# Attention rows transposed uncentred with column means taken from wqkv once, the null value products on VectorE, and new step orders

**Trace summary.** How to read it: one execution, slowest core, us unless ns; L and a number is a source line. 1 busy time by engine, 2 the same in 40 slices (tenths; PEclk the granted TensorE clock), 3 DMA queues, 4 the chain that set the end, 5 groups by cost and what they waited for, 6 DMA issues and landing times.

```text
span 297.8 us, 5928 instructions; the slowest of 8 cores (295.5 to 297.8 us)
## 1 busy us (share of the span) xinstructions
PE 262.1 (88%) x1992; PEld 225.5 (76%) x1992; DVE 216.9 (73%) x776; ACT 195.3 (66%) x397; POOL 146.4 (49%) x189
## 2 busy tenths in 40 slices
PE   2399698878899879989999999978989599999995
PEld 1399588557566669789999999937556388999995
DVE  3799776589734467788878778967986549888672
ACT  2586798675574459588758768418658637689572
POOL 2033087831899406043657996333314406556752
PEclk9999779675555599999999999977556759999998
DMA  7889980000000000000599960000000000000000
GB/s 150 192 168 196 339 142 15 1 1 2 0 3 0 0 2 1 2 0 1 85 136 137 136 77 3 0 0 2 2 0 2 1 0 2 1 2 1 2 19 20
DMA packets 15711, 13.75 MB, mean 46 GB/s; under 512 B 1904, under 2 KB 13632, under 8 KB 15680
## 3 DMA queue, kind: packets, MB, share of 16 engines
q1 hardware_dynamic: 15680, 13.36, 25.6%
HBM read 12.04 MB, written 1.31 MB: 45 GB/s over the span
## 4 chain that ended last, share of the span: by engine, by line
PE 64%; DVE 10%; ACT 6%; SPq 6%; issue 4%; POOL 4%; DMA 4%; DVEq 0%; ACTq 0%; POOLq 0%
PE s_banks L232 7%; PE s_banks L262 6%; PE s_banks L534 6%; PE s_banks L234 6%; PE s_banks L233 6%; PE s_banks L256 6%; PE s_banks L257 6%; DMA ffn_down_raw<-in_down 4%; PE s_banks L590 3%; PE s_banks L541 3%; DVE s_junk L765 2%; PE s_banks L242 2%; SPq L1010 2%; PE s_banks L552 2%; PE s_banks L562 2%
## 5 line engine op out<-in xcount | busy, mean ns | idle before, releaser
L363 POOL TENSOR_TENSOR s_h_lo<-s_h,s_h_hi 128x512 fp32r<-128x512 f32 x56 | 75.5, 1357 | 79.5 <-ACT s_h L345 76.1
L340 ACT ACTIVATE s_h_hi<-s_scaled 128x512 fp32r<-128x512 f32 x96 | 59.7, 630 | 20.4 <-DVE s_scaled L391 12.7
L391 DVE SCALAR_TENSOR_TENSOR s_scaled<-s_banks,b,s_wb 128x256 f32<-128x256 f32 x128 | 54.1, 476 | 11.9 <-PE s_banks L234 11.1
L232 PE MATMUL s_banks<-s_x_hi,ffn_up_hi 128*128 128x256 f32 x192 | 58.6, 305 | 4.7 <-DVE ffn_up_lo L1025 4.1
L233 PE MATMUL s_banks<-s_x_lo,ffn_up_hi 128*128 128x256 f32 x192 | 56.0, 292 | 0.0
L234 PE MATMUL s_banks<-s_x_hi,ffn_up_lo 128*128 128x256 f32 x192 | 56.0, 291 | 0.0
L256 PE MATMUL s_banks<-s_h_hi,ffn_down_hi 128*128 128x256 f32 x192 | 50.6, 287 | 0.0
L257 PE MATMUL s_banks<-s_h_hi,ffn_down_lo 128*128 128x256 f32 x192 | 49.4, 281 | 0.0
L345 ACT ACTIVATE s_h<-s_scaled 128x512 f32<-128x512 f32 x76 | 47.2, 622 | 0.0
L232 PEld LDWEIGHTS s_banks<-s_x_hi,ffn_up_hi 128*128 128x128 f32 x192 | 38.6, 201 | 6.8 <-issue 4.9
L262 PE MATMUL s_banks<-s_h_lo,ffn_down_hi 128*128 128x256 f32 x192 | 39.0, 286 | 3.0 <-DVE s_h_lo L401 2.9
(11 more groups left out here) (162 smaller groups left out, 518.3 us busy)
## 6 DMA issues: line engine op xcount, KB each, us to landing
ffn_up_raw<-in_up SPq DMA_DIRECT2D x4, 512.0 KB, 12.0
ffn_down_raw<-in_down SPq DMA_DIRECT2D x4, 512.0 KB, 12.3
table_k<-curves_dram SPq DMA_DIRECT2D x16, 128.0 KB, 6.9
table_q<-curves_dram SPq DMA_DIRECT2D x16, 128.0 KB, 9.8
ffn_up_raw<-in_up SPq DMA_DIRECT2D x4, 256.0 KB, 7.2
ffn_down_raw<-in_down SPq DMA_DIRECT2D x4, 256.0 KB, 8.2
curves_dram<-s_curves SPq DMA_DIRECT2D x4, 256.0 KB, 14.5
wqkv<-in_wqkv SPq DMA_DIRECT2D x2, 192.0 KB, 3.5
```

The costliest lines, as they stand in the source:

```text
L232: mm(u, f.up_hi[:, k, :], m.x_hi[:, :], start=True, stop=False)
L340: nc.scalar.activation(m.h_hi[:, j % NH, :], m.scaled[:, j % NS, :], rounded).then_inc(s.hi_full, 1)
L363: nc.gpsimd.tensor_tensor(m.h_lo[:, j % NH, :], m.h[:, j % NH, :], m.h_hi[:, j % NH, :].bitcast(fp32), ALU.subtract).then_inc(s.lo_pool, 1)
L391: i = v.scalar_tensor_tensor(out=m.scaled[:, j % NS, k * T:(k + 1) * T], in0=s.ps[:, j % NU, k * T:(k + 1) * T], scalar=f.b1[:, 2 * j + k: ...
```

**Timings so far.**

| | before |
|---|---|
| measured time, median of 3 runs | 299.09 us (298.99 to 300.18) |
| the profiled execution: time of its slowest core, which is its span | 297.8 us (core 1; all cores 295.5 to 297.8) |
| busy: PE, PEld, DVE, ACT, POOL | 262.1, 225.5, 216.9, 195.3, 146.4 us |
| share of the chain that ended last | PE 64%, DVE 10%, ACT 6%, SPq 6%, issue 4%, POOL 4%, DMA 4% |
| granted TensorE clock, 0 to 30 us, 60 to 110 us, 110 to 180 us | 1.00, 0.58 to 0.59, 1.00 |
| granted TensorE clock, 180 to 205 us, 205 to 235 us, 260 to 298 us | 0.91, 0.61, 0.98 |

**Task.**

```python
def _layernorm(x, axis=-1, eps=1e-05):
    m = jnp.mean(x, axis=axis, keepdims=True)
    v = jnp.var(x, axis=axis, keepdims=True)
    return (x - m) / jnp.sqrt(v + eps)

# _L0_attn: 16 heads; half of each head's q and k is turned by rope; every head also has one
# constant "null" key and value that each row may attend to
vn = jnp.broadcast_to(v_null.reshape(1, 1, H, v_hd).transpose(0, 2, 1, 3), (b, H, 1, v_hd))
v_full = jnp.concatenate([vn, v], axis=2)
...
probs = jax.nn.softmax(scores, axis=-1).astype(v.dtype)
out = jnp.einsum('bhqk,bhkd->bhqd', probs, v_full)

# _L1_attn: 16 heads, causal, with a bias by relative position
qkv = (x @ qkv_w.T + qkv_b).reshape(B, T, 3, H, D)

x = x + 0.5 * _L0_ffn_ref(_layernorm(x, axis=-1), ...)
x = x + _L0_attn_ref(_layernorm(x, axis=-1), ...)
x = x + 0.5 * _L0_ffn_ref(_layernorm(x, axis=-1), ...)
x = x + 0.5 * _L1_ffn_ref(_layernorm(x, axis=-1), ...)
x = x + _L1_attn_ref(_layernorm(x, axis=-1), ...)
x = x + 0.5 * _L1_ffn_ref(_layernorm(x, axis=-1), ...)
```

**Change tried.**

- After the loads, TensorE multiplies a 128 x 128 matrix whose entries are all 1/128 with each of the two wqkv matrices, and VectorE subtracts the result, the column means, from them. With such weights a row's mean has no part in the product, so in attn0 and attn1 the rows are transposed as they are, without `xn`: VectorE makes no subtraction there, and TensorE waits for the rows instead of for the centred rows. The ffn stages are as before.
- The means are put in the bank that stream 1's first `down` takes, which now waits for both subtractions.
- The product of null value and null probability (128 x 256) moves from GpSimd to VectorE, behind ScalarE's exponential of the null scores.
- Several semaphores of attention become steps of the stream's `link` (an increment, and a wait for it).
- All four strings of TURNS are rewritten.

```diff
 TURNS = {
     "vector": (
-        "004003333333330333303121000200021000331000201001111111111011010011100010010001100000000001101111111111111111"
+        "003043333033333301130230003002030001231002020101111111011101110101000010100010010000000011011111111111011111"
...
     "tensor": (
-        "000000000000120000000000001001000001000101110111111111111011111111111111101000010000000010010011100001010011"
+        "000000000002000001000000000021021000011000110111110111111011111111111111111010000100000000100110000110010101"
...
@@ norm_dve
     i.then_inc(s.stats_ready, 1)
+    if STAGES[n].startswith("attn"):
+        return
     yield
     dve.wait_ge(s.stats_ready, n + 1)
@@ norm_pe
-    pe.wait_ge(s.xn_ready, n + 1)
+    if STAGES[n].startswith("ffn"):
+        pe.wait_ge(s.xn_ready, centred_rows(n))
+        rows = s.norm.xn
+    else:
+        pe.wait_ge(s.x_done, n)
+        rows = s.x
     for t in range(ST):
-        i = nc.tensor.transpose(s.ps[:, 0, t * P:(t + 1) * P], s.norm.xn[:, t, :], g.ident[:, :])
+        i = nc.tensor.transpose(s.ps[:, 0, t * P:(t + 1) * P], rows[:, t, :], g.ident[:, :])
@@ ffn_pe, down
-            pe.wait_ge(g.curve_step, 3)
+            pe.wait_ge(g.centred, 2)
@@ attn_pool
-            if pair == NULLS_AFTER:
-
-                yield
-                pool.wait_ge(s.for_pool, 1)
-                v.tensor_tensor(w.nulls[:, :, :, :],
...
@@ attn_dve
-        dve.wait_ge(s.top_ready, 2)
         v.tensor_tensor(w.null_d[:, :], w.null_s[:, :], w.top[:, :, :].rearrange("p t h -> p (t h)"), ALU.subtract).then_inc(s.null_in, 1)
+        yield
+        dve.wait_ge(s.act_copied, 1)
+        link(v.tensor_tensor(w.nulls[:, :, :, :],
+                             f.v_null[:, :].rearrange("p (h d) -> p h d", d=HD).unsqueeze(1).broadcast_to([P, ST, H, HD]),
+                             w.null_p[:, :].rearrange("p (t h) -> p t h", h=H).unsqueeze(3).broadcast_to([P, ST, H, HD]), ALU.mult))
@@ vector, prepare
-                dve.wait_ge(load_attn, FOR_ATTN)
+                dve.wait_ge(column_means, 1)
+                v.tensor_tensor(a0.wqkv[:, :], a0.wqkv[:, :], far_bank[:, 0:3 * D], ALU.subtract).then_inc(centred, 1)
+                yield
+                dve.wait_ge(column_means, 2)
+                v.tensor_tensor(a1.wqkv[:, :], a1.wqkv[:, :], far_bank[:, 0:3 * D], ALU.subtract).then_inc(centred, 1)
+                dve.wait_ge(centred, 2)
                 v.tensor_scalar(a0.wqkv[:, 0:D], a0.wqkv[:, 0:D], float(HD // 2) ** -0.5, None, ALU.mult)
@@ vector, constants
+                v.memset(g.averaging[:, :], 1.0 / D)
@@ tensor, prepare
+                for n, weights in enumerate((a0.wqkv, a1.wqkv)):
+                    yield
+                    if n == 0:
+                        pe.wait_ge(load_attn, FOR_ATTN)
+                        pe.wait_ge(curve_step, 3)
+                    else:
+                        pe.wait_ge(centred, n)
+                    nc.tensor.matmul(far_bank[:, 0:3 * D], g.averaging[:, :], weights[:, :], start=True, stop=True).then_inc(column_means, 1)
```

More of the change, by code:

```diff
@@ L41 @@
 PAIRS = H // 2
-NULLS_AFTER = 5
 VALUES_LAG = 4
@@ L90 @@
     "vector": (
-        "004003333333330333303121000200021000331000201001111111111011010011100010010001100000000001101111111111111111"
-        "100000010011100000010001000100101110011101110101100001101001000110000111101001000111000110101111001001100100"
-        "110001110001100000010101101011101110011111110011101111110001100010000110001000100101001001111010010110111101"
-        "111111111"),
+        "003043333033333301130230003002030001231002020101111111011101110101000010100010010000000011011111111111011111"
@@ L95 @@
+        "110000001001011000001000100010010111001110111010011000110010100101000101101100100011001110101111000010110010"
+        "110001100101000000011110110010101110111111010110111001110101100100001100010010100100011111100111100011110111"
+        "01111101"),
     "scalar": (
-        "002222020220200000100000130300031011131101111111011131010000013133111111000000000000000000100111011111110111"
-        "111101101001000010000000100001101110111011111010111000010000010000100001010011010001100101101111011100110000"
@@ L98 @@
-        "111111111111110111100000000000000000000010010111111111110111111111101010000100000001000000101010001001110011"
-        "10010111101111111111111111"),
+        "202202022000200020010000310003103101111011311101131111001000011111111000000000003000000001011110111111011111"
+        "110110130001030001000000010001101110111011111010101010010000010000100010110101000100010101110011111001100010"
+        "111111111111110110110000000000000000000000110111110111111111111101111010000100000001000010011010110001011101"
@@ L100 @@
+        "11101001111111010111111101"),
     "gpsimd": (
-        "001000212110000021221111100200002020022121211221111010100011100010000201020011100101001111111111000001111100"
-        "1000000001010111111111"),
+        "010000221100010022112111100002220000211112221101121200001110001000022001001110001010111111111100000111011001"
+        "00001010101011111011"),
     "tensor": (
-        "000000000000120000000000001001000001000101110111111111111011111111111111101000010000000010010011100001010011"
@@ new lines @@
+        "011000000101100010111100011101110011110110111110110110101001010000100000000000010010000010010001111111001111"
+        "111101110101100110101110011000100000000010000100001000010100010111001010100110001100001010100010111011011111"
+        "111110111100001111110000111111100011111110010100010000010111010010101101000110011110010101110011101101111111"
+        "101101100110001000100000000000001001001000000000100100111110011011111110101100011111111100011111101111100110"
+        "1111110111110101101"),
@@ L129, in scale_later, with centred_rows @@
     return STAGES[n] != "ffn1"
+def centred_rows(n):
+    return sum(kind.startswith("ffn") for kind in STAGES[:n + 1])
 def norm_dve(nc, dve, s, n):
@@ L469 @@
 ATTN_SEMS = ("proj_psum proj_copied rotary_step qkv_ready hi_staged lo_staged slots_clear stage_ready null_prod null_score "
-             "kq_psum kq_copied s1_full s1_read top_ready slot_step slots_ready max_psum q2_ready s2_full s2_biased p_raw "
-             "from_pool pv_done o_copied ob_psum null_in for_pool fin_step rows_biased att_ready aT_psum aT_ready out_psum")
+             "kq_psum kq_copied s1_full s1_read slots_ready max_psum q2_ready s2_full s2_biased p_raw "
+             "from_pool pv_done o_copied ob_psum null_in act_copied rows_biased att_ready aT_psum aT_ready out_psum")
 HALF_HEADS = H // 2
@@ L480, in bank_read @@
 def bank_read(s, h):
-    return (s.for_pool, 1 + routed(h)) if h in ROUTED else (s.s2_biased, h + 1 - routed(h))
+    return (s.act_copied, 1 + routed(h)) if h in ROUTED else (s.s2_biased, h + 1 - routed(h))
 def biased_ready(s, h):
@@ L626, in copy_scores @@
             act.wait_ge(s.p_raw, H * b + h - NB + 1)
-        nc.scalar.copy(w.biased[:, h % NB, :], s.ps[:, BANK[h], 0:HC]).then_inc(s.for_pool, 1)
+        nc.scalar.copy(w.biased[:, h % NB, :], s.ps[:, BANK[h], 0:HC]).then_inc(s.act_copied, 1)
     yield from norm_act(nc, act, s, n)
@@ L682, in attn_act @@
             act.wait_ge(s.null_in, 1)
-            nc.scalar.activation(w.null_p[:, :], w.null_d[:, :], ACT.Exp).then_inc(s.for_pool, 1)
+            nc.scalar.activation(w.null_p[:, :], w.null_d[:, :], ACT.Exp).then_inc(s.act_copied, 1)
     yield
@@ L716, in attn_pool @@
         yield
-        pool.wait_ge(s.xn_ready, n + 1)
+        pool.wait_ge(s.xT_psum, n + 1)
         v.tensor_tensor(s.x[:, :, :], s.x[:, :, :], f.bo[:, :].unsqueeze(1).broadcast_to([P, ST, D]), ALU.add).then_inc(s.rows_biased, 1)
@@ L738, in attn_pool @@
             keep(pair)
-            if pair == NULLS_AFTER:
-                yield
-                pool.wait_ge(s.for_pool, 1)
-                v.tensor_tensor(w.nulls[:, :, :, :],
-                                f.v_null[:, :].rearrange("p (h d) -> p h d", d=HD).unsqueeze(1).broadcast_to([P, ST, H, HD]),
-                                w.null_p[:, :].rearrange("p (t h) -> p t h", h=H).unsqueeze(3).broadcast_to([P, ST, H, HD]),
-                                ALU.mult)
     else:
@@ L751, in attn_pool @@
                 pool.wait_ge(g.load_tables, 16 * 4 * P // COPIES)
-            pool.wait_ge(s.for_pool, 1 + routed(h))
+            pool.wait_ge(s.act_copied, 1 + routed(h))
             at = w.biased[:, h % NB, :]
@@ L755, in attn_pool, with attn_dve @@
             v.tensor_tensor(at[:, T:HC], at[:, T:HC], f.bias_k(h, P), ALU.add).then_inc(s.from_pool, 1)
-def attn_dve(nc, dve, s, g, f, n, b):
+def attn_dve(nc, dve, s, g, f, link, n, b):
     w, v = s.attn, nc.vector
@@ L778, in place_maxima @@
             nulls = w.null_s[:, :].rearrange("p (t h) -> p t h", h=H)[:, :, here]
[L779 to L782, removed]
+            link(v.tensor_tensor(w.top[:, :, here], w.top[:, :, here], nulls, ALU.max))
```

(15 more changed lines are left out.)

**Predicted.** TensorE was taken to bound the kernel, busy 262.1 of 297.8 us. The terms -1.3 - 0.3 - 0.5 - 0.2 + 0.3 - 0.5 = -2.5 us took 299.1 to 296.6 us, range 293.6 to 299.4 us.

**Outcome.** New time over old: 0.9953, so close to no change.

| | before | after |
|---|---|---|
| measured time, median of 17 runs | 299.09 us | 298.20 us |
| ratio to the kernel before | 1 | 0.9953 (95% interval 0.9936 to 0.9971), that is -1.4 us (-1.9 to -0.9) |
| profiled execution: span of the slowest core | 297.8 us | 296.0 us (core 3) |
| the same execution: fastest core, mean of the eight | 295.5, 296.6 us | 291.3, 293.2 us |
| mean granted clock over the cores | 0.855 | 0.877 |

In two of the changed kernel's 17 runs (313.8 and 314.6 us) one half of the cores had a granted clock of 0.75 to 0.78 instead of about 0.88; the median counts them, the ratio leaves them out.

What follows compares the result with a forecast made beforehand.

Steps and rivals of the forecast that it cites:

- a loss of 0.3 us where weights arrive: Between 20 and 33 us: two added products and two VectorE subtractions fall where TensorE idles for weights; about 0.3 us remains.
- the strongest way to be slower: First 40 us: averaging ahead of attention loads, or subtractions ahead of stream 0's feed-forward, stalls every engine; near 301 us (slower: 0.12).
- 1.3 us from the shorter chain in attn1 of stream 1: Opening of attn1, stream 1: transposing the rows as they are lets TensorE start about 1.3 us sooner, on the path.
- 0.3 us from the same chain in attn0 of stream 0: Opening of attn0, stream 0: TensorE idled only 0.37 us and ScalarE fetches the result at 40.83 us; perhaps 0.3 us won.
- 0.5 us from the two other openings and four pairs of subtractions less: Other two attention openings, covered by the other stream: shorter chains and fewer subtractions may be worth 0.5 us together.
- 0.5 us from the new orders: The rewritten engine orders fit the shortened chains and may close another 0.5 us.
- 0.2 us from freeing GpSimd: Null products in attention: moving them off GpSimd frees it while it is seldom waited for, some 0.2 us.

**Why the prediction's range held and its terms did not.**

I forecast 296.6 us, 2.5 us faster, in a range of 293.6 to 299.4 us. The measured ratio of 0.9953 is 1.4 us faster, with a median of 298.2 us. Direction and range held. The sum behind them did not: the main loss was missing, and the largest gain stood in it with a fraction of its size. That the two errors pull in opposite directions, and so left the total in the range, is luck.

**The main cause of the outcome.** Two effects of opposite sign. The change without its new opening is worth 3.3 us: with only the first steps of VectorE's and ScalarE's orders put back, the kernel took 0.9891 of the time before. The new opening, in which the first steps of stream 0 stand behind steps that wait for the first weight load, gives 1.9 us of that away (0.9953 less 0.9891). Put into the kernel before by itself, it cost 2.2 us (1.0073).

**Step: a loss of 0.3 us where weights arrive.** This step failed, in two places. The larger loss came from steps that I had not looked at: VectorE's first split of the weights went ahead of the gate constants, and ScalarE's first weight copy ahead of the copy of the transposed rows. ScalarE's copy waits for the first weight load, and VectorE's split for that copy; the copy began between 5.3 and 8.7 us, by core. On the slowest core TensorE had its transposes done at 5.3 us, yet the rows were copied at 8.99 us and the gate product began at 10.6 us; with the old first steps it began at 5.9 us. The first scaled tile was ready at 14.9 to 18.4 us instead of 15.5 to 16.0 us. In the kernel before the same load landed as unevenly, at 5.4 to 9.3 us, and its first scaled tiles were ready within 0.5 us of each other all the same. Both first steps were put back together, so how much each costs is not shown. I had named a stall ahead of stream 0's work as the strongest way to be slower, by other instructions and at 301 us. A stall of this kind was there, at 0.6% of the time, and belonged in the sum.

The smaller loss is the averaging itself. I had put it at 0.3 us net. With the averaging and the uncentred rows in the old orders and the old opening, stream 0 ended its first stage at 36.0 us instead of 34.6 us and stream 1 at 52.9 us instead of 52.0 us, on the mean of the cores. I had priced a product at 0.37 us from a row of 1.46 us that I read as four products; it is two products of two instructions each, so 0.73 us, and in the changed kernel's slowest core the two took 0.81 and 0.91 us. And the wait of 1.77 us that was to take them in was on the slowest core alone: on the seven others the same product waited 0.27 to 0.31 us.

The Trainium skill, page "PSUM — Partial Sum Buffer", section "Engine vs sequencer instructions", says that the queues of ScalarE, VectorE and GpSimd are strictly first in, first out. The trace agrees: the copy of the rows needed nothing that came after 5.3 us, and stood behind the weight copy until 8.99 us.

**Why the metric saw less than the profile.** The metric is the slowest of eight cores. Stage by stage the mean core ended 3.7 us earlier (2.1 us lost in the opening, 2.4 us won in attn0, 0.7 us in the middle, 2.4 us in attn1, 0.3 us at the end), but the opening now follows the landing of the first loads, core by core: the three cores with the first load at 8.5 us or later had their first scaled tile at 18.1 to 18.4 us, the four with it before 6 us at 14.9 to 16.6 us. The core with the load at 5.3 us ended its first stage at 35.0 us and its span at 291.3 us; the one with the load at 8.5 us at 38.9 us and 296.0 us. Another core with the load at 8.5 us still ended at 291.4 us, because it is one of the two on which attn1 was 3.6 us shorter, at a higher clock. With the old first steps the slowest core's span was 294.2 us instead of 296.2 us, the mean core's 292.7 us instead of 293.7 us, and the cores were 3.5 us apart instead of 5.4 us (means over 4 and 15 runs): of the 2 us that the metric recovered, one is the mean core's and one is spread.

**Step: 1.3 us from the shorter chain in attn1 of stream 1.** Right in its mechanism and about right in its size. The transposes did start 1.3 us sooner behind the update of the rows (0.04 us instead of 1.37 us). The mean over the cores says 2.4 us (54.6 to 52.2 us), but that is not the chain alone: the length of the stage follows the clock that the core was granted in it.

| attn1 of stream 1, by core | lasts, us | granted clock over the stage |
|---|---|---|
| kernel before, eight cores | 53.9 to 55.1 | 0.59 to 0.65 |
| changed kernel, six cores | 53.0 to 53.1 | 0.61 |
| changed kernel, two cores | 49.5 | 0.72 |
| changed kernel with the old first steps, seven cores | 53.0 to 53.1 | 0.61 |
| the same, one core | 51.7 | 0.67 |
| changed kernel with the rows centred again, five cores | 54.6 | 0.62 to 0.63 |
| the same, three cores | 55.7 to 56.0 | 0.57 to 0.60 |

At a like clock uncentred rows are worth 1.5 us (54.6 to 53.1 us). The slowest core had 0.9 us of it between the two kernels (53.9 to 53.0 us), with a granted clock of 0.65 before and 0.61 after. The other 0.9 us of the mean are the two cores at 0.72, which no step of mine foresaw and which the metric does not count.

The clock also acts inside the stage. Behind the wait of 1.4 us the four products with wqkv took 2.65 to 2.93 us on all eight cores before, on the slowest at a granted clock of 0.55, close to the lower level of 1.2 GHz; without the wait they took 1.56 us on all eight, on the slowest at 1.00, the level of 2.4 GHz. From the update of the rows to ScalarE's staging of k it was 5.66 us before (194.70 to 200.36) and is 3.26 us now (193.73 to 196.99): 2.4 us, about 1.3 us from the chain and 1.1 us from the products. But most cores did not keep the 1.1 us: from the staging of k to the end of the stage the six cores at 0.61 took 49.8 us, and the cores of the kernel before 48.0 to 49.4 us. Nor does the wait decide alone. With the rows centred in the new orders the products took 2.70 to 2.93 us on all cores; with the new opening in the kernel before, where the wait is too, they took 1.56 us on three cores of eight; with uncentred rows in the old orders, where it is not, 2.5 to 2.6 us on two.

The Trainium skill, page "TensorE: Matmul & The Clock Gate", section "Part 1: The HAM clock gate", says that the throttled state is the default and that activity of TensorE releases it. The trace of the slowest cores agrees in direction: busy 1.1 us of three before the fall in the kernel before, 2.6 us of three in the same stretch of the changed kernel, where the fall comes later.

**Step: 0.3 us from the same chain in attn0 of stream 0.** Not borne out. I read the wait from the slowest core, where TensorE idled 0.37 us; on six of the eight cores it idled 1.37 to 1.39 us, so there was more to win than I thought. But the new orders do not take it: the transposes start 2.7 to 3.8 us behind the update of the rows, before it was 1.9 us. No run isolates this opening. In attn0 of stream 1 uncentred rows alone brought nothing (55.2 us beside 55.1 us in the old orders), and centring them again in the new orders made it 53.1 us beside 52.7 us.

**Step: 0.5 us from the two other openings and four pairs of subtractions less.** The premise holds: TensorE idled 0.00 us ahead of the transposes of those two openings on all eight cores before, so the other stream covered them. The size was not measured apart.

**Step: 0.5 us from the new orders.** The term was too small. Attn0 became 2.4 us shorter, 55.1 to 52.7 us, and 2.9 us between the two slowest cores. Uncentred rows alone did not do it, and the null value products did not either: with them back on GpSimd the stage lasted 53.0 us and the kernel took 0.9962. What is left is the rest of the new orders inside and ahead of attn0. Much of it goes with the clock: over the stage it was 0.57 to 0.66 on seven cores before and 0.68 to 0.71 after, and they gained 1.9 to 3.9 us; the eighth had 0.62 both times and gained about 0.3 us. Which steps of the orders lifted the clock was not tried and stays open.

**Step: 0.2 us from freeing GpSimd.** Not refuted, and not shown: 0.0009 between two ratios whose intervals are 0.0018 and 0.0026 to either side.

**An interaction.** Centring the rows again in the new orders cost 4.7 us, taking the centring away in the old orders gained nothing in the metric (1.0015). In the first case the stages of the mean core sum to 4.6 us: 0.7 in the opening, 0.4 in attn0, 0.6 in the middle, 2.9 in attn1, of which 1.5 us remain at a like clock. In the second the mean core gained 1.2 us, 2.2 us of it in attn1 less 1 us in the opening, but on the two cores that ended last attn1 took 53.9 and 54.1 us, at a clock of 0.59 and 0.56, where the kernel before took 53.9 to 55.1 us. So the 4.7 us are not the price of the chain, and why the new orders lose that much with centred rows is shown only in part. The 0.7 us at the end of ffn0 in the first case is small beside the 4.8 us by which the cores differ there, and I don't read it.

**What to carry to other kernels.**

Where an engine takes its steps in a fixed order, read the first steps of a new order against the loads: every step that waits for a load holds back all the steps behind it, and with a metric that is the slowest core the latest landing counts, not the mean one. A profile of the slowest core alone hides this; compare the same event on all cores. That holds for waits too: the wait of 1.77 us that I counted on was on one core of eight. A short wait removed can let the products behind it run at the higher clock, but read the stage to its end before you count that: of 2.4 us or more saved by the staging of k, most cores kept 1.5 us. Compare a stage between kernels on cores with a like clock. And test a change of data flow together with the order that was made for it, and read it by stages and by cores: a mean gain of 2.2 us in one stage was invisible in the metric, because another stage had lost about 1 us and the cores that ended last had hardly any of it.

**What the runs showed of the hardware that I had not expected.**

- The same first weight load (issued at 1.8 us) was taken up at 5.3 to 8.7 us after the start of the span, by core; in the kernel before with the new opening it was 5.0 to 9.3 us.
- A wait of 1.4 us of TensorE in an otherwise busy stretch went with the next four products of 128x384 taking 2.65 to 2.93 us on all eight cores of the kernel before; without it they took 1.56 us on all eight of the changed one. It is not all that decides: in the old orders without the wait they took 1.56 us on six cores and 2.5 to 2.6 us on two, and in the kernel before with the new opening, with the wait, 1.56 us on three cores and 2.9 us on five.
- The cores of one execution can take different clocks in one stage: in the changed kernel attn1 of stream 1 lasted 53.0 to 53.1 us on six cores, and 49.5 us on two cores whose granted clock between 205 and 235 us was 0.67 instead of 0.50.
